# First tile normalised on VectorE, powers of the second half formed by tile, and a new order of instructions on four engines

**Profile.** The page is one execution under the profiler, slowest core; times in us unless marked ns, Lnnn a source line. Parts: engine busy times, 40 slices in busy tenths (PEclk is TensorE's granted clock), DMA queues, the critical chain, the costliest instruction groups (busy, mean ns, idle before and its releaser), DMA issues. The chain is left out here.

```text
span 76.0 us, 2536 instructions; the slowest of 8 cores (75.4 to 76.0 us)
## 1 busy us (share of the span) xinstructions
PE 67.4 (89%) x946; PEld 52.6 (69%) x946; DVE 61.0 (80%) x200; ACT 54.0 (71%) x146; POOL 41.5 (55%) x92
## 2 busy tenths in 40 slices
PE   3996999998996998889998988999998999999930
PEld 3874736856494783574864627987997999999720
DVE  3847979979998829895998899585877996999970
ACT  1603798999999989769585598599997756865300
POOL 7550899902305572967938876033887499742200
PEclk9999999999999999999999999999999999999999
DMA  0997049920000000000000000000000000020002
GB/s 1 196 206 251 23 71 344 347 104 0 9 4 4 0 0 13 0 0 0 9 0 0 9 0 0 0 9 0 0 0 0 13 0 0 0 69 4 0 0 69
DMA packets 1900, 3.33 MB, mean 44 GB/s; under 512 B 472, under 2 KB 1376, under 8 KB 1760
## 3 DMA queue, kind: packets, MB, share of 16 engines
q1 hardware_dynamic: 1600, 2.98, 13.3%
q10 hardware_dynamic: 288, 0.20, 1.1%
HBM read 2.91 MB, written 0.26 MB: 42 GB/s over the span
## 5 line engine op out<-in xcount | busy, mean ns | idle before, releaser
L451 DVE TENSOR_REDUCE neg_max<-score_bank 128x8 f32<-128x512 f32 x16 | 10.7, 684 | 1.9 <-PE score_bank L443 1.8
L778 POOL TENSOR_SCALAR up_one<-up_one 128x256 f32<-128x256 f32 x16 | 6.6, 412 | 9.2 <-ACT up_one L758 4.3
L459 DVE TENSOR_TENSOR shifted<-score_bank,neg_max 128x512 f32<-128x512 f32 x16 | 10.8, 683 | 0.2
L473 ACT ACTIVATE probs_t<-score_bank 128x512 f32<-128x512 f32 x16 | 9.4, 602 | 1.0 <-PE score_bank L465 0.6
L465 PE MATMUL score_bank<-early_sb,shifted 128*128 128x128 f32 x64 | 9.4, 275 | 0.0
L465 PEld LDWEIGHTS score_bank<-early_sb,shifted 128*128 128x128 f32 x64 | 7.3, 141 | 1.7 <-DVE shifted L459 0.8
L787 DVE SCALAR_TENSOR_TENSOR act_e<-silu,up_one 128x256 f32<-128x256 f32 x16 | 7.2, 463 | 1.2 <-ACT silu L772 0.7
L820 DVE SCALAR_TENSOR_TENSOR early_sb<-score_bank,w_tok,early_sb 128x128 f32<-128x128 f32 x22 | 6.7, 344 | 1.0 <-PE score_bank L803 0.6
L803 PE MATMUL score_bank<-w_down,act_e 128*128 128x128 f32 x44 | 6.9, 279 | 0.3 <-DVE act_e L787 0.3
L188 ACT ACTIVATE xn<-early_sb,attend_shift_by,attend_rstd 128x128 f32<-128x128 f32 x8 | 4.0, 498 | 4.1 <-POOL attend_shift_by L184 4.1
L489 PEld LDWEIGHTS o_bank<-v_bd,probs_t 128*32 128x32 f32 x512 | 5.1, 110 | 1.9 <-ACT probs_t L473 1.2
(11 more groups left out here) (174 smaller groups left out, 196.5 us busy)
## 6 DMA issues: line engine op xcount, KB each, us to landing
w_gate_up<-in_gate_up SPq DMA_DIRECT2D x1, 1024.0 KB, 7.5
w_down<-in_down SPq DMA_DIRECT2D x1, 512.0 KB, 6.0
w_sq<-in_squares SPq DMA_DIRECT2D x1, 448.0 KB, 4.3
early_sb<-in_early SPq DMA_DIRECT2D x1, 256.0 KB, 5.5
out<-early_sb SPq DMA_DIRECT2D x2, 128.0 KB, 1.7
keys_sb<-in_keys_in SPq DMA_DIRECT2D x1, 192.0 KB, 5.2
keys_sb<-in_keys_in SPq DMA_DIRECT2D x1, 142.5 KB, 2.9
early_sb<-in_early ACTq DMA_DIRECT2D x1, 128.0 KB, 5.4
```

Of the source, the lines that this page charges most:

```text
L451: dve.tensor_reduce(neg_max[:, i, s * HALF:(s + 1) * HALF], by_score(score_banks[i % 2][s][:]), AX.X, ALU.max, negate=True).then_inc(max_d ...
L459: dve.tensor_tensor(by_score(shifted[i % 2][:, s]), by_score(score_banks[i % 2][s][:]), neg_max[:, i, s * HALF:(s + 1) * HALF].unsqueeze(2 ...
L473: act.activation(probs_t[i % 2][:, s * PAIRS:(s + 1) * PAIRS, :], score_banks[i % 2][s][:].rearrange("p (n t) -> p n t", t=P), ACT.Exp, sc ...
L778: pool.tensor_scalar(up_one[k][:], up_one[k][:], LIMIT + 1.0, 1.0 - LIMIT, ALU.min, ALU.max).then_inc(clipped, 1)
```

**Starting point.**

| what | value |
|---|---|
| time before, median of 3 (lowest to highest) | 78.05 us (77.94 to 78.2) |
| the profiled execution: its own time | 77.78 us |
| its span, slowest core (all cores) | 76.0 us (75.4 to 76.0) |
| PE busy | 67.4 us, 89% |
| PE weight loads busy | 52.6 us, 69% |
| DVE busy | 61.0 us, 80% |
| ACT busy | 54.0 us, 71% |
| POOL busy | 41.5 us, 55% |
| mean granted TensorE clock, by core | 0.986 to 1.0 |

**Reference program.**

```python
x = x + L0_xattn(layernorm(x), ctx, ctx)      # 16 heads of 8, softmax over 64 keys of the sequence
x = x + L0_ffn(layernorm(x))                  # sigmoid(xr @ Wr.T) * (relu(xk @ Wk.T)**2 @ Wv.T), shifted tokens
x = x + L1_xattn(layernorm(x), ctx, ctx)      # with biases and an output projection
x = x + L1_ffn(layernorm(x)):
    scores = softmax(flat @ router.T + router_bias)
    topk_vals, topk_idx = top_k(scores, 2)    # w holds the two scores, 0 elsewhere
    gu = einsum('th,ehf->tef', flat, gate_up) + gate_up_bias
    act = (clip(up, -7, 7) + 1) * gate * sigmoid(1.702 * gate)
    out = einsum('teh,te->th', einsum('tei,eih->teh', act, down) + down_bias, w)
```

**Change tried.** Three things are done. Tile 0 of layer 0 is normalised by DVE in one instruction, (x - mean) * rstd, so that POOL forms no shift for it and ACT no longer applies it. The powers of the second half are formed by POOL in two instructions, one for each tile, with a clip of two units between them. And the lists of PE, ACT, POOL and DVE are put in a new order: many calls stand in another place, among them the transpose of tile 0 (now ahead of the projection of the further keys), the normalisation of tile 1 on ACT (now behind the placing of the values), the measure of layer 1's first tile on DVE (now ahead of the maxima of run 3). Filler matmuls (hold_clock) are 6 before and after.

```diff
@@ -174,24 +174,30 @@
                 dve.wait_ge(stats_done, n + 1)
                 dve.bn_aggr(moments[:, n, :], stats[:, n, :]).then_inc(moments_done, 1)
 
-            def factor(pool, n):
+            def scale(pool, n):
                 pool.wait_ge(moments_done, n + 1)
                 pool.tensor_tensor(var_eps[:, n:n + 1], moments[:, n, 1:2], eps[:], ALU.add).then_inc(eps_done, 1)
                 pool.wait_ge(eps_done, n + 1)
                 pool.tensor_tensor(rstd[:, n:n + 1], var_eps[:, n:n + 1], minus_half[:], ALU.pow).then_inc(rstd_done, 1)
 
+            def normalise_now(dve, n, t):
+                dve.wait_ge(rstd_done, n + 1)
+                dve.tensor_scalar(target[n][:], x_all[:, t, :], moments[:, n, 0:1], rstd[:, n:n + 1], ALU.subtract, ALU.mult).then_inc(normed, 1)
+
+            def factor(pool, n):
+                scale(pool, n)
                 pool.wait_ge(rstd_done, n + 1)
                 pool.tensor_scalar(shift_by[:, n:n + 1], moments[:, n, 0:1], rstd[:, n:n + 1], -1.0, ALU.mult, ALU.mult).then_inc(shift_done, 1)
 
             def apply(act, n, t):
-                act.wait_ge(shift_done, n + 1)
+                act.wait_ge(shift_done, n + 1 - early)
                 act.activation(target[n][:], x_all[:, t, :], ACT.Identity, bias=shift_by[:, n:n + 1], scale=rstd[:, n:n + 1]).then_inc(normed, 1)
 
-            return measure, factor, apply, normed
-
-        attend_measure, attend_factor, attend_apply, attend_normed = layer_norm("attend", RUNS, xn)
-        mix_measure, mix_factor, mix_apply, mix_normed = layer_norm("mix", TILES, xf)
-        moe_measure, moe_factor, moe_apply, moe_normed = layer_norm("moe", TILES, xm)
+            return measure, factor, apply, normed, scale, normalise_now
+
+        attend_measure, attend_factor, attend_apply, attend_normed, scale_first, attend_now = layer_norm("attend", RUNS, xn, early=1)
+        mix_measure, mix_factor, mix_apply, mix_normed, _, _ = layer_norm("mix", TILES, xf)
+        moe_measure, moe_factor, moe_apply, moe_normed, _, _ = layer_norm("moe", TILES, xm)
 
 
         consts_set = sem("consts_set")
@@ -373,7 +379,12 @@
                 dve.wait_ge(rest_loaded if t else early_loaded, 16)
             attend_measure(dve, i, t)
 
+        def normalise_first(dve):
+            attend_now(dve, 0, 0)
+
         def apply_run(act, i):
+            if i == 1:
+                act.wait_ge(attend_normed, 1)
             attend_apply(act, i, RUN_AT[i][1])
 
         def add_bias(pool, t):
@@ -670,10 +681,10 @@
             act.wait_ge(chain[0], 3)
             act.activation(powers[0][:], ranked[0][:, :, 0:EXPERTS], ACT.Exp).then_inc(powered, 1)
 
-        def raise_logits(pool, g):
+        def raise_logits(pool, g, j):
             pool.wait_ge(ranked_set, 1)
             pool.wait_ge(chain[g], 3)
-            pool.tensor_tensor(powers[g][:], e_base[:], ranked[g][:, :, 0:EXPERTS], ALU.pow).then_inc(powered, 1)
+            pool.tensor_tensor(powers[g][:, j], e_base[:, j], ranked[g][:, j, 0:EXPERTS], ALU.pow).then_inc(powered, 1)
 
         def rank_experts(dve, g):
 
@@ -690,7 +701,7 @@
 
         def weigh_experts(dve, g):
 
-            dve.wait_ge(powered, g + 1)
+            dve.wait_ge(powered, 1 + HALF_TILES * g)
             dve.tensor_reduce(row_stat[g][:, 1, :], powers[g][:], AX.X, ALU.add).then_inc(chain[g], 1)
             dve.wait_ge(chain[g], 7)
             dve.reciprocal(row_stat[g][:, 2, :], row_stat[g][:, 1, :]).then_inc(chain[g], 1)
...
@@ -852,123 +863,123 @@
             def _(pe):
                 warm_up(pe, 4)
                 project_keys(pe, 0)
+                turn_tokens(pe, 0)
+                hold_clock(pe, 1)
+                project_keys(pe, 1)
+                project_queries(pe, 0)
+                hold_clock(pe, 1)
+                project_values(pe, 0)
+                scores(pe, 0)
+                project_keys(pe, 2)
                 hold_clock(pe, 1)
                 hold_clock(pe, 1)
-                project_keys(pe, 1)
-                turn_tokens(pe, 0)
+                turn_tokens(pe, 1)
+                turn_shifted(pe, 0, 0)
+                project_queries(pe, 1)
                 hold_clock(pe, 1)
                 hold_clock(pe, 1)
-                project_queries(pe, 0)
-                project_values(pe, 0)
-                scores(pe, 0)
-                hold_clock(pe, 1)
-                turn_tokens(pe, 1)
-                project_keys(pe, 2)
-                project_queries(pe, 1)
-                hold_clock(pe, 1)
-                turn_shifted(pe, 0, 0)
+                turn_shifted(pe, 0, 1)
                 turn_tokens(pe, 2)
                 scores(pe, 1)
-                turn_shifted(pe, 0, 1)
+                mix_values(pe, 0)
                 project_queries(pe, 2)
                 project_values(pe, 1)
-                mix_values(pe, 0)
+                turn_shifted(pe, 1, 0)
                 scores(pe, 2)
-                turn_shifted(pe, 1, 0)
                 turn_tokens(pe, 3)
                 turn_shifted(pe, 1, 1)
+                turn_mix(pe, 0)
                 project_queries(pe, 3)
                 mix_values(pe, 1)
-                scores(pe, 3)
-                turn_mix(pe, 0)
+                project_mix(pe, 0)
                 turn_shifted(pe, 2, 0)
                 turn_shifted(pe, 2, 1)
-                project_mix(pe, 0)
                 mix_kv(pe, 0)
-                turn_shifted(pe, 3, 0)
...
@@ -978,106 +989,105 @@
                 act.dma_start(early_sb[:, COL_X:COL_X + D], early[:, COL_X:COL_X + D]).then_inc(early_loaded, 16)
                 act.dma_start(early_sb[:, 0:COL_X], early[:, 0:COL_X]).then_inc(ident_loaded, 16)
                 load_exp(act)
-                apply_run(act, 0)
                 copy_tokens(act, 0)
                 copy_keys(act)
                 copy_queries(act, 0)
+                place_values(act, 0)
                 apply_run(act, 1)
-                place_values(act, 0)
+                build_second_keys(act, 0)
                 copy_tokens(act, 1)
                 apply_run(act, 2)
+                exponentiate(act, 0, 0)
                 copy_queries(act, 1)
-                build_second_keys(act, 0)
                 build_second_keys(act, 1)
+                exponentiate(act, 0, 1)
                 copy_tokens(act, 2)
-                exponentiate(act, 0, 0)
-                exponentiate(act, 0, 1)
                 build_second_keys(act, 2)
+                build_second_keys(act, 3)
+                build_second_keys(act, 4)
                 copy_queries(act, 2)
                 apply_run(act, 3)
                 place_values(act, 1)
                 exponentiate(act, 1, 0)
                 copy_tokens(act, 3)
+                apply_mix(act, 0)
                 exponentiate(act, 1, 1)
-                build_second_keys(act, 3)
+                copy_mix(act, 0)
+                build_second_keys(act, 5)
                 copy_queries(act, 3)
-                build_second_keys(act, 4)
-                apply_mix(act, 0)
-                build_second_keys(act, 5)
...
@@ -1091,53 +1101,54 @@
             @block.gpsimd
             def _(pool):
                 zero_values(pool)
-                attend_factor(pool, 0)
+                scale_first(pool, 0)
                 attend_factor(pool, 1)
+                attend_factor(pool, 2)
                 build_keys(pool, 2, 0)
-                attend_factor(pool, 2)
                 build_keys(pool, 2, 1)
+                attend_factor(pool, 3)
+                mix_factor(pool, 0)
                 build_keys(pool, 3, 0)
-                attend_factor(pool, 3)
                 build_keys(pool, 3, 1)
-                mix_factor(pool, 0)
                 mix_factor(pool, 1)
                 attend_factor(pool, 4)
+                split_lo(pool, 0)
+                add_bias(pool, 0)
                 mix_factor(pool, 2)
-                add_bias(pool, 0)
+                split_lo(pool, 1)
                 attend_factor(pool, 5)
-                split_lo(pool, 0)
-                mix_factor(pool, 3)
...
                 clip_unit(pool, 6)
-                moe_rest(pool, 3)
                 clip_unit(pool, 7)
-                raise_logits(pool, 1)
+                raise_logits(pool, 1, 0)
                 clip_unit(pool, 8)
                 clip_unit(pool, 9)
+                raise_logits(pool, 1, 1)
                 clip_unit(pool, 10)
                 clip_unit(pool, 11)
...
@@ -1148,48 +1159,48 @@
             @block.vector
             def _(dve):
                 set_constants(dve)
+                set_more_constants(dve)
                 zero_second_values(dve)
-                set_more_constants(dve)
                 measure_run(dve, 0)
+                normalise_first(dve)
+                mask_key_bias(dve)
                 build_first_keys(dve)
                 measure_run(dve, 1)
-                mask_key_bias(dve)
+                build_more_keys(dve)
                 measure_run(dve, 2)
```

(137 more changed lines are left out.)

46 lines of the change are left out of this document (20 added, 26 removed).

**Estimate beforehand.** No single engine was taken to bound 12 to 48 us, and PE to bound 48 to 72 us. Terms 0.1 + 0.75 - 0.3 = 0.55 us faster, taken as 0.45: 77.6 us, range 76.8 to 78.5.

**Outcome.** Run time stayed within half a per cent, down by 0.35%.

The changed kernel took 0.9965 of the time before (95% interval 0.9949 to 0.9981): 0.27 us less than the 78.02 us that the kernel before took beside it, thus about 77.75 us. The profiled execution took 77.69 us.

A forecast was written before the change was run, and what follows sets the result against it.

The forecast's parts named there:

- Step 1: Start of layer 0: tile 0 normalised on DVE and its transpose, worth 0.3 us at most, counted as 0.
- Step 2: Second half's power on POOL, 3.13 us: halved, the clips behind it come earlier; counted as 0.1 us faster.
- Step 3: 12 to 48 us: the new order recovers a quarter of the 3.01 us of PE idle, 0.75 us faster.
- Step 4: Tile 1's normalisation, behind the placing of the values, starts about 2 us later; costs up to 0.3 us.

**Why the prediction was right in direction and range, and wrong in its steps.**

**What it said and what came.** 77.6 us with a range of 76.8 to 78.5, most likely faster, by 0.45 us. Measured: 0.9965 of the time before (0.9949 to 0.9981), 0.27 us faster. The direction held and the time lies in the range, but that was in good part luck: the sum was 0.1 us for the two powers, 0.75 us for idle time won back early in the kernel and -0.3 us for a late first tile, and none of the three came as priced.

**The main cause.** The changed kernel is faster because VectorE takes the mean and variance of tile 3 for the experts' part ahead of the sum of unit 0 (adding that expert's output into x), and because they reach a GpSimd that is free. GpSimd's factor (the reciprocal root and the shift of that layer norm), the clips behind it, ScalarE's copies and TensorE's transpose and down projections all follow earlier. TensorE's lead over the kernel before is 0.00 us at 56.8 us and 0.64 us at 60.1 us. With these two neighbours exchanged back, and nothing else, the kernel took 1.0032 (0.9998 to 1.0066) of the time before instead of 0.9965, and TensorE started the down projection of unit 11 at 68.18 instead of 67.58 us (68.13 before). The same exchange made in the kernel before took 1.0022 (0.9998 to 1.0045), no gain: GpSimd, still busy with the factor of tile 2 and two clips, couldn't start the factor of tile 3 earlier (54.9 to 55.6 us with it, 54.8 to 55.4 before). So two more things belong to it. One is the order that frees GpSimd in time (tile 2's measure at 50.44 instead of 51.60 us). The other is the changed order of the lists behind 53 us: with the changed lists up to 53 us and the old ones behind them, the measure of tile 3 came at 54.02 us as in the full change, but GpSimd took a clip ahead of the factor, and the kernel took 0.9993 (0.997 to 1.0017). The lead also has to be kept: with one power for the second half in place of two, TensorE still starts unit 9 at 60.25 us (60.13 in the changed kernel, 61.13 before), but the down projection of unit 11 at 68.48 us.

**Step 1, the first tile: held as a sum.** The prediction gave VectorE's normalisation and the earlier transpose 0 us, because the transpose also waits for the identity. The transpose came earlier (5.88 instead of 6.37 us, medians of the eight cores), and with the changed lists up to 53 us alone, this step in them, the kernel took 0.9993. The identity's landing at 6.56 us was that of one core, where the transpose (7.18 us; 6.86 is its weight load) stood behind a projection that had waited for a load of its own; on the other seven cores the identity landed at 4.9 to 5.7 us. The step by itself was not undone in a run, so its own share isn't shown.

**Step 2, the power: the term was mis-sized.** It was put at 0.1 us, because TensorE had only 0.46 us of idle time there. With one power again in the changed order the kernel took 1.0049 (1.0024 to 1.0075) instead of 0.9965 of the time before, 0.84% or 0.66 us. What was left out is the engine beside it: VectorE is busy 7.67 of the 8 us from 64 to 72 us before and 7.38 us after (medians), and a power of 2.97 us kept it waiting 1.11 us for one clip. TensorE needs VectorE's acts and sums, so the hole reaches it. The 0.66 us are what the split saves within the changed order, where VectorE takes the act of unit 8 ahead of the weights; in the old order it was not run.

**Step 3, the order: the wrong stage.** The prediction expected a quarter of 3.01 us of TensorE's idle time from 12 to 48 us to come back. Nothing of it lasted: TensorE is level with the kernel before at 39 us, 0.36 us ahead at 44 us and level again at 53 us, and with the old lists from there on the kernel took 0.9993. The gain is in the stage whose limit was read as 0.46 us of idle time. That reading failed as well. TensorE's busy time from 48 to 72 us even fell (23.54 to 23.18 us) while it got through the same work sooner: what stands as busy holds short waits too. In the kernel before two down projections start 0.94 us apart at 56.62 and 57.56 us where others start 0.44 us apart, so 0.5 us is lost, and the row shows 0.30 us of idle time. The Trainium skill, "Perfetto Trace Analysis", section "Identifying the Most-Contended Engine", says that the busy share of matmuls is not a good measure of how close TensorE is to its limit; these two rows agree with it.

**Step 4, tile 1 late: about right in time, wrong in price.** Its normalisation was expected about 2 us later and started 1.6 us later (10.17 against 8.58 us, medians), and TensorE fell 1.15 us behind, at 19 us. The prediction charged 0.3 us for good. The lag was 0.04 us at 23.7, 0.45 us again at 29.3 and nothing at 39 us: all of it had been made up by then.

**What the sum didn't have.** A loss of 0.40 us at the end: the sum of biases was put right behind the turning of the weights and waits 0.45 us for ScalarE's copy. With the down projection of unit 13 put back between the two, the kernel took 0.991 (0.9878 to 0.9942). So the order won some 0.6 us of lead and gave 0.4 us of it back, and 0.27 us were left in the measured time.

**What stays open.** The halves don't add: the changed lists up to 53 us alone took 0.9993, those behind 53 us alone 1.004, together 0.9965. Undoing the exchange in the full change gives the times of the late half alone (unit 11 at 68.18 us in both), but the exchange added to that half gave back only 0.22 of the 0.60 us (1.0009, unit 11 at 67.96 us). With the changed lists from 44 us on the kernel took 0.9987 (0.9962 to 1.0013; 67.92 us). Some 0.34 us of TensorE's lead thus hangs on the order ahead of 44 us or on the joint of the lists there, and which calls carry it was not isolated.

Open too is what the new front costs. In the five kernels that have it, 31 of 63 executions had a core some 2 us late, with no core's granted clock under 0.978; in the kernel before and the five others with its front it was none of 162. The one such core that was traced stood idle for 0.98 us before the transpose of tile 0, until the identity had landed, and then took 1.49 instead of 0.81 us for the next projection. With the change TensorE is idle there for 0.49 us or more on every core traced; before, two filler matmuls and another projection stood ahead of the transpose. But the wait alone doesn't do it: in the kernel with one power again, a core waited 1.57 us, kept its pace (0.81 us) and ended 0.7 us late. Putting the transpose back was not run, so the cause is not shown, and the gain of 0.27 us counts only the executions without such a core.

**What to carry to other kernels.**

Compare two orders by the time at which an engine has finished the same set of calls. Here busy shares pointed to the wrong stage and the visible wait to the wrong call: taking that wait away in the kernel before (a down projection moved behind the logits) brought 0.9989 (0.9965 to 1.0013), no proven gain. Where all engines are nearly full, look for the small item that several others queue behind, here a measure of two short instructions (0.29 and 0.18 us) whose factor stands ahead of clips in GpSimd's list, and see that the engine it goes to is free when it arrives. Where independent work can stand between, don't put a consumer right behind its producer's round trip through another engine: here that cost 0.4 us.

**What the runs showed of the hardware.**

- GpSimd's power is paid by the element: 128x1 took 0.55 us, 128x8 1.71 us and 128x16 3.13 us (2.97 us in the run with one power again). From 8 to 16 columns that is (3.13 - 1.71) / 8 = 0.18 us for each element of a row (0.16 us by the shorter one), while ScalarE's exponential of the same 128x16 took 0.23 us. GpSimd's subtraction took 0.73 us for 128x256 and 0.46 us for 128x128, (0.73 - 0.46) / 128 = 2.1 ns for each element. The Trainium skill, "GPSIMD Engine Reference", section "Elementwise — side-by-side cycle accounting", gives 4497 ns for an addition of 2048 elements, which makes an estimate of about 2.2 ns each; the trace agrees with that. The power costs some 75 to 85 times as much as this case's subtraction. Splitting it costs little in all: 2 x 1.71 = 3.42 us against 2.97 to 3.13 us.
- One tensor_scalar of VectorE normalised 128x128 in 0.35 us; ScalarE's activation took 0.49 us and needed a 0.27 us shift from GpSimd ahead of it.
